# One order of attention groups for four sequences, local blocks of 32 queries, and causal masks added as matrix products

## The chip, the cores and the metric

The kernel runs on one core of one Trainium2 chip. The metric is the device time of one execution in microseconds (us), lower is better. TensorE, VectorE, ScalarE and GpSimd stand in the profile as PE (its weight loads apart, as PEld), DVE, ACT and POOL; SP issues most of the DMAs.

## The reference

Four sequences of 512 tokens with 128 features go through a global attention layer, a local attention layer, a layer norm, and a mixture of eight experts of which each token uses two. The two attentions differ in their masks only (and in how keys and values are made):

```
x = x + global_latent_attn(rmsnorm(x, norm1_w), ...)   # 16 heads of 8, 4 key/value heads
x = x + local_gqa_attn(rmsnorm(x, norm2_w), ...)
...
causal = i[:, None] >= i[None, :]                      # global
mask = (diff >= 0) & (diff < WIN)                      # local, WIN = 32 keys back
...
x = _layernorm(x + attention)
x = _layernorm(x + experts(x))       # top 2 of 8, silu(x @ gate) * (x @ up) @ down
```

The scale of one expert is the mean weight of its tokens, so the experts need the routing of all 2048 tokens before the first row can be finished. The expert part starts when every sequence has been routed.

## The kernel before

Every engine has its own program in program order, and engines wait for each other by semaphores. A sequence (b0 to b3; `it` and `u` are its two binary digits) passes six pieces of work: first-layer preparation (projection, rotation, norms, splitting q and k into two fp16 terms, transposes), global attention, second-layer preparation (normalise and transpose the outputs, project, residual, project again, rotate and so on), local attention, finish (normalise, transpose, project, residual, layer norm) and route (logits, choice of two experts, ranks, eight indirect DMAs by POOL that scatter rows to DRAM).

Attention works in groups. A group is one ScalarE exponential over 128 x 1024 scores (`probs<-ps_s`). `score` on PE fills one of two halves of `ps_s`, `exponential` on ACT turns it into one of six `probs` buffers, `value1` or `value2` on PE multiplies it with the values. PE may write scores n only when exponential n-2 is done.

- Global: 20 groups of a sequence. Two groups are a quad (all four key/value heads for the same keys). Scores are products over 32 rows of the array for two heads (L609). They are not masked; POOL sets the upper triangle of the diagonal blocks to zero after the exponential (L501), and the value products (L629) wait for that.
- Local: eight groups of a sequence, each 64 queries against 128 keys, with the keys of four heads in a zero-padded `kT2`, so that each product uses 128 rows (L615). A bias product of the same size precedes each of them (L613). One value unit per group (L645), and one copy of the outputs by ACT per two groups (L920).

The order is written out by hand: `attend` runs the groups of one sequence and one layer, and the pieces of preparation, finish and route of other sequences are put between them at numbered half-steps (`BESIDE_10 = (0, 2, 5, 5, 6, 8, 18, 19)` and so on); the same numbers are used by PE and ACT, while DVE has a list of its own. Blocks of groups follow each other as G0 G1 L0 L1 G2 G3 L2 L3 (G for global, L for local, with the number of the sequence). Beside G0 stands the first preparation of b1; beside G1 and L0 the second preparation of b0 and b1; beside L1 the finish of b0 and the first preparation of b2; beside G2 the finish of b1, first preparation of b3 and routing of b0; beside G3 the routing of b1 and second preparation of b2; beside L2 the second preparation of b3; beside L3 the finish and routing of b2. What is left of b3 comes after. A projection (L565) is fp32, and so are the transposes of outputs (L689, L697, L551, L713), the output projection (L705) and the router (L721); transposes of q and k (L580, L590) are fp16.

The expert part has 39 tiles, whose gate and up products are L832 and down products L841.

## Time and profile before

| | |
|---|---|
| median of 3 runs | 429.47 us (428.51 to 429.55) |
| profiled execution | 429.92 us |
| its span, first to last instruction | 428.2 us |
| busy: PE, DVE, ACT, POOL | 307.9, 219.5, 199.3, 130.8 us |
| mean granted TensorE clock | 0.878 of full speed |

The time of the profiled execution is 1.7 us more than its span. Full speed of the clock (1.0) is 2.4 GHz and 0.5 is 1.2 GHz. The busy time of PE contains the time in which the last product of a burst runs through the array, during which the next instruction has already started; where a price is wanted, the distance between two starts is used. In a row of a timeline, the first number is the start in the span, the second is the busy time of the whole row, and a bracket shows how long the engine had been idle and for whom it waited.

### The profile page before, as it was taken

Reading aid. Unit: us, or ns where it says so; the run is one execution under the profiler, and the core shown is the slowest. Engines: PE = TensorE matmul, PEld = TensorE weight load, DVE = VectorE, ACT = ScalarE, POOL = GpSimd, SP = SyncE. Lnnn points to the kernel's source line nnn. Section 1 sums busy time; section 2 is a strip of 40 time slices with the busy share of each in tenths; the row PEclk is TensorE's granted clock in tenths of the full one; section 3 lists DMA queues with packets and bytes.
Section 4 is the critical chain, followed back from the end, with each engine's and each line's share of the span. In section 5 each row is a group of like instructions: output and inputs, shape, how many; then the busy total and the mean of one; then the engine's idle time right before and its main releaser. Section 6 shows DMA issues by size and latency. Waiting matters only on the chain. (4 is left out here: it accounts for less than half of the span.)

```text
span 428.2 us, 8752 instructions
## 1 busy us (share of the span) xinstructions
PE 307.9 (72%) x2759; PEld 221.6 (52%) x2760; DVE 219.5 (51%) x672; ACT 199.3 (47%) x309; POOL 130.8 (31%) x176
## 2 busy tenths in 40 slices
PE   3169887887786786787777973008999999999700
PEld 2132432554554133542554643007999999999700
DVE  3845338556554556678565454821434443444335
ACT  3089798356473974388464731101332233322304
POOL 9026337000000442137760024330333333323300
PEclk9669999898996898599998997556999999999965
DMA  6999990010000000000110001062676777777263
GB/s 192 230 260 229 207 185 4 2 51 0 2 2 0 1 2 2 1 2 1 53 53 1 2 14 38 20 217 88 197 234 219 233 238 239 235 222 237 71 200 100
DMA packets 39597, 45.84 MB, mean 107 GB/s; under 512 B 3472, under 2 KB 32704, under 8 KB 39440
## 3 DMA queue, kind: packets, MB, share of 16 engines
q1 hardware_dynamic: 36640, 38.06, 34.1%
q0 software_dynamic: 2640, 7.29, 5.2%
q8 instruction: 17, 0.28, 0.3%
q10 hardware_dynamic: 288, 0.11, 0.1%
q14 instruction: 12, 0.10, 0.1%
HBM read 30.25 MB, written 15.20 MB: 106 GB/s over the span
## 5 line engine op out<-in xcount | busy, mean ns | idle before, releaser
L946 ACT ACTIVATE probs<-ps_s 128x1024 f32<-128x1024 f32 x112 | 109.3, 1024 | 38.5 <-PE ps_s L615 21.0
L501 POOL TENSOR_SCALAR_AFFINE_SELECT probs<-probs 128x512 f32<-128x512 f32 (+1 forms) x80 | 51.2, 645 | 132.0 <-ACT probs L946 131.7
L832 PE MATMUL ps_s<-by_sin,staged 128*128 128x128 f32 x624 | 78.6, 281 | 0.0
L832 PEld LDWEIGHTS ps_s<-by_sin,staged 128*128 128x128 f32 x624 | 75.1, 197 | 0.1
L529 POOL DMA_INDIRECT expert_rows<-probs,idu x39 | 37.3, 958 | 86.9 <-DVE idu L1399 73.0
L1395 DVE TENSOR_TENSOR probs<-probs,ps_s 128x512 f32<-128x512 f32 x39 | 26.8, 688 | 54.2 <-PE ps_s L832 54.2
L1032 ACT ACTIVATE probs<-ps_s 128x512 f32<-128x512 f32 x39 | 23.3, 597 | 61.9 <-PE ps_s L832 61.9
L629 PE MATMUL ps_o<-probs,v 128*32 128x256 f32 (+3 forms) x512 | 46.4, 476 | 0.9 <-POOL probs L501 0.9
L511 POOL DMA_INDIRECT routed_rows<-x,slot x32 | 31.8, 992 | 49.2 <-issue 49.2
L841 PE MATMUL ps_w<-mlp_down_sb,probs 128*128 x312 | 42.1, 278 | 0.8 <-DVE probs L1405 0.7
L609 PE MATMUL ps_s<-qT,kT 32*128 32x384 f16 (+3 forms) x256 | 30.9, 330 | 11.4 <-ACT probs L946 9.8
L841 PEld LDWEIGHTS ps_w<-mlp_down_sb,probs 128*128 128x128 f32 x312 | 37.9, 192 | 1.7 <-issue 1.2
L613 PE MATMUL ps_s<-window_sb,half_sb 128*128 128x256 f16 x128 | 30.1, 276 | 11.1 <-ACT probs L946 5.9
L609 PEld LDWEIGHTS ps_s<-qT,kT 32*128 32x128 f16 x256 | 8.0, 94 | 45.4 <-ACT probs L946 35.8
L615 PE MATMUL ps_s<-qT,kT 128*128 128x256 f16 x128 | 30.1, 276 | 0.0
L1038 ACT COPY by_sin<-ps_w 128x128 f32<-128x128 f32 x39 | 10.4, 266 | 34.9 <-PE ps_w L848 19.3
L613 PEld LDWEIGHTS ps_s<-window_sb,half_sb 128*128 128x128 f16 x128 | 12.5, 97 | 20.6 <-issue 11.9
L1405 DVE SCALAR_TENSOR_TENSOR probs<-ps_w,mean_w,by_cos 128x128 f32<-128x128 f32 x39 | 13.7, 351 | 15.4 <-PE ps_w L841 15.4
L645 PE MATMUL ps_o<-probs,v 128*32 128x256 f32 x256 | 21.1, 420 | 0.0
L580 PE MATMUL ps_w<-half_sb,qk 128*128 128x128 f16 x128 | 10.9, 255 | 13.4 <-issue 13.4
L689 PE MATMUL ps_w<-eye_sb,o_sb 128*128 128x128 f32 x96 | 14.6, 302 | 7.7 <-DVE on L1197 5.4
L629 PEld LDWEIGHTS ps_o<-probs,v 128*32 128x32 f32 x512 | 12.9, 114 | 12.1 <-issue 6.8
(187 smaller groups left out, 408.5 us busy)
## 6 DMA issues: line engine op xcount, KB each, us to landing
staged<-in_experts SPq DMA_DIRECT2D x39, 512.0 KB, 3.4
routed_rows<-pad_rows SPq DMA_DIRECT2D x8, 1139.0 KB, 19.3
by_cos<-routed_rows SPq DMA_DIRECT2D x39, 67.0 KB, 2.7
mlp_down_sb<-in_down_t POOLq DMA_DIRECT2D x1, 2048.0 KB, 15.3
v<-expert_rows SPq DMA_DIRECT2D x4, 512.0 KB, 6.2
x_in<-in_x_tok SPq DMA_DIRECT2D x4, 256.0 KB, 3.2
xT<-in_x_feat SPq DMA_DIRECT2D x4, 256.0 KB, 4.2
expert_rows<-probs,idu POOLq DMA_INDIRECT x39, 2.4
```

The source lines that it names most:

```text
L501: nc.gpsimd.affine_select(out=tri, in_=tri, compare_op=ALU.is_ge, fill=0.0, base=0, pattern=pattern, channel_multiplier=-1).then_inc(maske ...
L511: nc.gpsimd.indirect_dma_start(rows, bass.IndirectOffsetOnAxis(ap=slot[u][:, k, t:t + 1], axis=0), x1[it * HALVES + u][:, t, :], None).the ...
L529: nc.gpsimd.indirect_dma_start(parts, bass.IndirectOffsetOnAxis(ap=idu[n][:, 0:1], axis=0), ys[n], None).then_inc(placed[n], 16)
L609: last = nc.tensor.matmul(ps_s[:, g % 2, 512 * h + off:512 * h + off + width], kT1[u][rows_j, P * kt:P * kt + P], qT[u][rows_j, c, P * kt: ...
L613: nc.tensor.matmul(ps_s[:, g % 2, 256 * j:256 * j + 256], eye16, window_sb[:, 0:REP * BLK], start=True, stop=False)
L615: last = nc.tensor.matmul(ps_s[:, g % 2, 256 * j:256 * j + 256], kT2[u][:, j, BLK * n:BLK * n + P], qT[u][:, :, BLK * n:BLK * n + BLK], st ...
L629: last = nc.tensor.matmul(ps_o[32 * j:32 * j + HW, bank, P * kt:S], v1[u][:, kt, j, c % 2, :], probs[(g + j // 2) % PN][:, col:col + width ...
L832: last = nc.tensor.matmul(ps_s[:, turn % 2, col:col + P], staged[turn][:, col:col + P], xsT[turn % 2], start=True, stop=True)
L841: last = nc.tensor.matmul(ps_w[:, 1, 0:D], hid[n][:, P * f:P * f + P], mlp_down_sb[:, bass.ds(e * (FC * D) + f * D, D)], start=(f == 0), s ...
L946: nc.scalar.activation(probs[g % PN][:, :], ps_s[:, g % 2, :], ACT.Exp, scale=SCALE).then_inc(exped.sem, 1)
L1032: nc.scalar.activation(sg[n], ps_s[:, n, 0:F], ACT.Silu).then_inc(silu_ready, 1)
L1395: nc.vector.tensor_tensor(hid[n], sg[n], ps_s[:, n, F:2 * F], ALU.mult).then_inc(hid_ready, 1)
```

## The change

One list, `TIMELINE`, gives the order of all quads of all sequences and both layers, and PE, ACT and DVE all walk through it, with the side pieces at half-steps of the whole list (quad i has half-steps 2i and 2i+1). The blocks follow as G0 G1 L0 G2 L1 G3 L2, then five empty steps, L3, seven empty steps. Value products run two steps behind their scores across the borders of blocks. DVE's side pieces are cut finer and interleaved. q, k, `rot`, `on` and `oT` have buffers for each layer, and all tokens are loaded at the start.

Local attention has two quads of a sequence: blocks of 32 queries against 64 keys, two blocks stacked in the 128 partitions, with scores as products over 32 rows for two heads alternating. One bias product of 512 columns goes ahead for each head. ACT copies outputs once for each quad. Causal masks of the global layer are no longer POOL's: each diagonal block of scores gets a product of 128 columns over the full array that adds -30000 above the diagonal.

```diff
+TIMELINE = ([(0, 0, k) for k in range(10)] + [(0, 1, k) for k in range(10)] + [(1, 0, k) for k in range(2)]
+            + [(0, 2, k) for k in range(10)] + [(1, 1, k) for k in range(2)]
+            + [(0, 3, k) for k in range(10)] + [(1, 2, k) for k in range(2)] + [None] * 5
+            + [(1, 3, k) for k in range(2)] + [None] * 7)
...
+                if l == 0:
+                    for kt, c, off, width in parts1(k):
+                        for h, rows_j in heads:
+                            nc.tensor.matmul(ps_s[:, n % 2, 512 * h + off:512 * h + off + width],
+                                             kT[0][u][rows_j, PAD + P * kt:PAD + P * kt + P], qT[0][u][rows_j, c, P * kt:S],
+                                             start=(off == 0), stop=False, skip_group_check=True)
+                    for kt, c, off, width in parts1(k):
+                        for h, rows_j in heads:
+                            last = nc.tensor.matmul(ps_s[:, n % 2, 512 * h + off:512 * h + off + P], eye16, window_sb[:, P:2 * P],
+                                                    start=False, stop=True, skip_group_check=True)
+                else:
+                    each_query = eye16[:, 0:PAD].unsqueeze(1).broadcast_to((P, 512 // PAD, PAD))
+                    for h, rows_j in heads:
+                        nc.tensor.matmul(ps_s[:, n % 2, 512 * h:512 * h + 512], window_sb[:, 0:P], each_query,
+                                         start=True, stop=False, skip_group_check=True)
+                    for piece in range(4):
+                        t, par = 2 * k + piece // 2, piece % 2
+                        for half_no in range(2):
+                            keys = slice(HALF * half_no, HALF * half_no + HALF)
+                            at = P * t + HALF * half_no + PAD * par
+                            for h, rows_j in heads:
+                                col = 512 * h + P * piece
+                                last = nc.tensor.matmul(ps_s[keys, n % 2, col:col + P], kT[1][u][rows_j, at:at + HALF],
+                                                        qT[1][u][rows_j, :, at:at + PAD], start=False, stop=(piece == 3),
+                                                        skip_group_check=True)
...
+            for i, quad in enumerate(TIMELINE):
+                if quad is not None:
+                    score(2 * quads_to[quad] - 2)
+                for work in beside:
+                    work(2 * i)
+                if quad is not None:
+                    score(2 * quads_to[quad] - 1)
+                if i >= LAG and TIMELINE[i - LAG] is not None:
+                    value(quads_to[TIMELINE[i - LAG]] - 1)
+                for work in beside:
+                    work(2 * i + 1)
...
-            def masks(it, u):
-                for n in range(GROUPS[0]):
-                    g = first[0, u] + n
-                    pool.wait_ge(exped.sem, exped.at(it, g + 1))
-                    pool.sem_inc(pool_passed, 1)
-                    tri, pattern = diagonals(g, n // 2)
-                    nc.gpsimd.affine_select(out=tri, in_=tri, compare_op=ALU.is_ge, fill=0.0, base=0,
...
-BESIDE_10 = (0, 2, 5, 5, 6, 8, 18, 19)
...
+SECOND = {0: (15, 24, 26, 28, 29, 31, 34, 38, 39), 1: (35, 48, 50, 53, 54, 56, 59, 62, 63),
+          2: (59, 72, 74, 76, 77, 79, 82, 86, 87), 3: (83, 92, 93, 94, 95, 96, 98, 100, 101)}
```

The nine numbers of `SECOND` are: copy of the first half of global outputs, turning them, turning the normalised ones, output projection, turning x2, projection, root of the norms, turning queries, turning keys.

On PE, inside G0 (quads 4 to 7 of b0, beside the first preparation of b1), before the change; L609 are scores, L629 values, L580 and L590 the transposes of b1's queries and keys:

```order
L629 MATMUL ps_o<-probs,v_0 32x512 x4
L609 MATMUL ps_s<-qT,kT_0 128x128 x2
L609 MATMUL ps_s<-qT,kT_0 128x384 x2
L609 MATMUL ps_s<-qT,kT_0 128x128 x2
L609 MATMUL ps_s<-qT,kT_0 128x384 x2
L629 MATMUL ps_o<-probs,v_0 32x128 x4
L629 MATMUL ps_o<-probs,v_0 32x384 x4
L580 MATMUL ps_w<-half_sb,qk_1 128x128 x16
L609 MATMUL ps_s<-qT,kT_0 128x256 x4
```

The same place after the change, where L581 are scores, L586 the causal products and L621 values:

```order
L621 MATMUL ps_o<-probs,v_0 32x128 x4
L621 MATMUL ps_o<-probs,v_0 32x384 x4
L581 MATMUL ps_s<-qT_0,kT_0 128x128 x2
L581 MATMUL ps_s<-qT_0,kT_0 128x384 x2
L586 MATMUL ps_s<-window_sb,half_sb 128x128 x4
L556 MATMUL ps_w<-half_sb,qk_1 128x128 x16
L581 MATMUL ps_s<-qT_0,kT_0 128x128 x2
L581 MATMUL ps_s<-qT_0,kT_0 128x384 x2
L586 MATMUL ps_s<-window_sb,half_sb 128x128 x4
L621 MATMUL ps_o<-probs,v_0 32x256 x8
```

Each group's scores got a burst of two or four causal products behind them, and the transposes of b1's queries stand two and a half steps earlier.

On DVE, the second preparation of b1 and what comes behind it, before the change (L1143 to L1157 split and copy q, k and v, L1162 and L1169 take the turned queries and keys, L1193 and L1197 normalise b0's local outputs):

```order
L1143 COPY qk_1<-qk_1 128x4x16x8 x2
L1144 COPY qk_1<-qk_1 128x4x4x8
L1145 COPY qk_1<-qk_1 128x4x4x8
L1155 TENSOR_TENSOR v_1<-raw,inv 128x4x4x8
L1156 COPY v_1<-v_1 64x4x4x8
L1157 COPY v_1<-v_1 64x3x4x8
L1162 COPY qT<-ps_w 128x4x256
L1169 COPY kT_1<-ps_w 32x512 x4
L1193 RECIPROCAL rden<-ps_w 128x16 x2
L1197 TENSOR_TENSOR on<-ps_w,rden 128x128 x2
```

The same preparation after the change, from the row behind its last value copy on; L1117 copies b2's first global outputs, L1147 to L1160 are b0's residual and statistics, and L1110 and L1112 take b1's turned queries and keys:

```order
L1117 COPY o_sb_0<-ps_o 128x512
L1147 TENSOR_TENSOR z<-ps_w,x_both 128x512
L1150 BN_STATS stats<-z 128x6 x4
L1154 TENSOR_TENSOR ln_s<-stats 128x4
L1155 TENSOR_TENSOR ln_s<-stats 128x4
L1156 TENSOR_TENSOR ln_s<-stats 128x4
L1157 TENSOR_SCALAR ln_s<-ln_s 128x4
L1158 TENSOR_TENSOR ln_s<-ln_s 128x4
L1159 TENSOR_SCALAR ln_s<-ln_s 128x4
L1160 SCALAR_TENSOR_TENSOR ln_s<-ln_s 128x4
L1110 COPY qT_1<-ps_w 128x4x256
L1112 COPY kT_1<-ps_w 128x512
```

Pieces of other sequences now stand inside the preparation, between the split of q and k and the copies of what PE turned, where before the whole preparation ran in one piece; the keys are one copy instead of four.

## Rows read from the trace of the kernel before

**Rows 1.** The page: the span and section 1, busy time by engine.

```profile
span 428.2 us, 8752 instructions
PE 307.9 (72%) x2759; PEld 221.6 (52%) x2760; DVE 219.5 (51%) x672; ACT 199.3 (47%) x309; POOL 130.8 (31%) x176
```

**Rows 2.** Busy time of each engine in six stretches, with granted clock.

```profile
core 0: us, PE busy (x) PEld busy (x) DVE busy (x) ACT busy (x) POOL busy (x), PEclk, DMA share, GB/s
22.00:48.00 26.00, 21.49 (x204) 8.45 (x204) 12.47 (x25) 22.69 (x28) 11.83 (x20) 0.84 1.20 238
48.00:76.00 28.00, 22.12 (x223) 9.99 (x224) 15.34 (x30) 22.54 (x28) 13.43 (x21) 0.98 0.63 115
76.00:136.00 60.00, 45.51 (x424) 29.65 (x422) 34.36 (x99) 31.40 (x46) 0.42 (x1) 0.93 0.03 10
136.00:206.00 70.00, 54.04 (x506) 25.66 (x506) 44.33 (x136) 47.44 (x62) 28.43 (x42) 0.85 0.01 3
206.00:232.00 26.00, 19.89 (x182) 12.98 (x183) 16.16 (x37) 15.04 (x21) 13.07 (x14) 0.93 0.12 38
232.00:254.00 22.00, 18.74 (x183) 12.71 (x182) 10.41 (x54) 11.62 (x17) 0.70 (x1) 1.00 0.01 2
```

**Rows 3.** Groups of instructions by line: ACT's exponentials and output copies, POOL's masks.

```profile
L946 ACT ACTIVATE probs<-ps_s 128x1024 f32<-128x1024 f32 x112 | 109.3, 1024 | 38.5 <-PE ps_s L615 21.0 <-PE ps_s L609 17.1
L501 POOL TENSOR_SCALAR_AFFINE_SELECT probs<-probs 128x512 f32<-128x512 f32 (+1 forms) x80 | 51.2, 645 | 132.0 <-ACT probs L946 131.7
L920 ACT COPY o_sb<-ps_o 128x512 f32<-128x512 f32 x16 | 9.3, 582 | 9.9 <-PE ps_o L645 9.9
```

**Rows 4.** Timeline in G0: first score, a run of exponentials, PE later.

```profile
22.55 0.61 PE L609 MATMUL ps_s<-qT,kT 32*128 32x512 f16 x2 [0.72 <-ACT qT L910]
...
32.98 11.26 ACT L946 ACTIVATE probs<-ps_s 128x1024 f32<-128x1024 f32 x12 [0.65 <-PE ps_s L609]
...
42.46 0.39 PE L609 MATMUL ps_s<-qT,kT 32*128 32x128 f16 x4 [0.20 <-ACT probs L946]
42.78 1.07 PE L629 MATMUL ps_o<-probs,v 128*32 128x128 f32 x16
43.79 1.07 PE L580 MATMUL ps_w<-half_sb,qk 128*128 128x128 f16 x16
44.79 0.39 PE L609 MATMUL ps_s<-qT,kT 32*128 32x256 f16 x4
```

**Rows 5.** Timeline of PE in L0: a projection, values, one group of scores, values.

```profile
89.14 1.54 PE L565 MATMUL ps_w<-wqkv,xT 128*128 128x192 f32 x8
90.61 0.64 PE L645 MATMUL ps_o<-probs,v 128*32 128x256 f32 x8
91.18 0.28 PE L613 MATMUL ps_s<-window_sb,half_sb 128*128 128x256 f16 x1
...
92.16 0.64 PE L645 MATMUL ps_o<-probs,v 128*32 128x256 f32 x8
```

**Rows 6.** Timeline of the second preparation of b3: DVE, then the first score of L3.

```profile
206.63 1.42 DVE L1179 COPY o_sb<-ps_o 128x512 f32<-128x512 f32 x2
217.51 0.83 DVE L1113 TENSOR_TENSOR by_cos<-raw,rope_sb 128x640 f32<-128x640 f32 x1 [2.91 <-ACT raw L896]
228.47 0.69 DVE L1162 COPY qT<-ps_w 128x1024 f16<-128x1024 f16 x1 [0.93 <-PE ps_w L580]
229.82 1.77 DVE L1169 COPY kT<-ps_w 32x512 f16<-32x512 f16 x4 [0.65 <-PE ps_w L590]
231.85 0.27 PE L613 MATMUL ps_s<-window_sb,half_sb 128*128 128x256 f16 x1 [1.50 <-DVE kT L1169]
```

**Rows 7.** Timeline of PE at the end of attention and the start of the experts.

```profile
251.80 1.07 PE L689 MATMUL ps_w<-eye_sb,o_sb 128*128 128x128 f32 x8
252.79 0.64 PE L645 MATMUL ps_o<-probs,v 128*32 128x256 f32 x8
...
290.56 0.45 PE L848 MATMUL ps_w<-eye_sb,by_cos 128*128 128x128 f32 x1 [15.88 <-DMA by_cos<-routed_rows]
```

More of the change, by code:

```diff
@@ L194, in events, with prep_events @@
             return [[Event(sems[u], per1 + per2, l * per1, start) for u in range(HALVES)] for l in range(2)]
+        def prep_events(name, per, start=0):
+            sems = [sem(f"{name}{u}") for u in range(HALVES)]
+            return [[Event(sems[u], per, l * PASSES * per, start) for u in range(HALVES)] for l in range(2)]
         rope_sb = sb("rope_sb", [P, 2, 2, QT, HD // 2])
@@ new lines, in score @@
+            def score(n):
+                l, b, k = ORDER[n // 2]
+                it, u = divmod(b, HALVES)
+                if k == 0 and n % 2 == 0:
+                    for event in (qT_a, qT_b, kT_ready):
+                        pe.wait_ge(event[l][u].sem, event[l][u].at(it, 1))
+                pe.wait_ge(exped.sem, exped.at(0, max(n - 1, 0)))
+                heads = [(h, slice(HW * (2 * (n % 2) + h), HW * (2 * (n % 2) + h) + HW)) for h in range(2)]
+                if l == 0:
[23 more added lines that the diff above has]
+                                                        skip_group_check=True)
+                last.then_inc(scores, 1)
@@ L682, in turn_outputs @@
+                last.then_inc(pv.sem, 1)
+                if ends:
+                    o[bank].lend(o_out[l][u], it, (k // 5 if l == 0 else k) + 1)
+                    uses[0] += 1
+            def turn_outputs(it, l, u):
+                for n in range(2):
                     pe.wait_ge(o_out[l][u].sem, o_out[l][u].at(it, (2, n + 1)[l]))
-                    w[n % 2].wait_free(pe)
+                    w[n].wait_free(pe)
                     for k in range(4):
@@ L1341, in _, with first_layer, work @@
-            residual2(chain, last, 1)
-            take_logits(chain, last, 1)
-            choose(chain, last, 1)
-            place(chain, last, 1)
-            add_weights(chain, last, 1)
+            chain = Chain(dve, dve_own, base=own.n)
+            def first_layer(b, steps):
+                it, u = divmod(b, HALVES)
+                def work(n):
+                    if n == steps[0]:
+                        rotate(chain, it, 0, u)
+                        mean_squares(chain, it, 0, u)
+                    if n == steps[1]:
+                        scale(chain, it, 0, u)
+                        scale_values(chain, it, 0, u)
+                    if n == steps[2]:
+                        copy_heads(chain, it, 0, u)
+                return work
@@ new lines, in finish, with work, route @@
+            def finish(b, steps):
+                it, u = divmod(b, HALVES)
+                def work(n):
+                    if n == steps[2]:
+                        normalise(chain, it, 1, u)
+                    if n == steps[4]:
+                        residual2(chain, it, u)
+                    if n == steps[5]:
+                        first_result(chain, it, u)
+                return work
+            def route(b, steps):
+                it, u = divmod(b, HALVES)
+                def work(n):
+                    if n == steps[0]:
+                        take_logits(chain, it, u)
+                        choose(chain, it, u)
+                    if n == steps[1]:
+                        take_ranks(chain, it, u)
+                        place(chain, it, u)
+                        add_weights(chain, it, u)
+                return work
@@ L1346, in _ @@
+            beside = ([second_layer(b, SECOND[b]) for b in range(B)] + [first_layer(b, FIRST[b]) for b in range(1, B)]
+                      + [finish(b, FINISH[b]) for b in range(B)] + [route(b, ROUTE[b]) for b in range(B)])
+            for n in range(len(ALONE)):
+                first_layer(0, ALONE)(n)
+            for n in range(2 * len(TIMELINE)):
+                for work in beside:
+                    work(n)
             after_loop = chain.base + chain.n
```

597 lines of the change are left out of this document (229 added, 368 removed).

## The prediction

> **What bounds the kernel now.** I read the page first, then the windows by stage, the groups by line, and the timelines of single stretches. The page shows no engine that is full over the span: PE is busy 72% of it, and part of that is the expert stage [rows 1]. So the question is stage by stage. Attention lasts from the first score of G0 at 22.55 [rows 4] to the last value product of L3, which starts at 252.79 [rows 7]. The windows [rows 2] show three kinds of stretch in it. In G0 and G1 (22 to 76) ACT is busy 22.7 of 26 and 22.5 of 28 us: exponentials run one behind the other, twelve in 11.26 us, 0.94 each [rows 4], and PE has short waits for them. In L0 and L1 (76 to 136) nobody is full: PE 45.5 of 60, DVE 34.4, ACT 31.4. There a chain through all engines (turn, normalise, project, rotate, split, turn) sets the pace, with only eight exponentials per local block to fill it. In G2 and G3 (136 to 206) PE has 54.0 of 70 at a granted clock of 0.85, ACT 47.4, DVE 44.3: pieces of three sequences wait for each other. POOL's masks look heavy, 51.2 us in all, but POOL waits 131.7 us for ACT [rows 3]. They are no bound of their own.
>
> Then the chain alone decides: b3's global outputs are copied at 206.63, and its first local score starts at 231.85, 25.2 us later [rows 6]. L3 takes 21.4 us from there to the end of its values (252.79 + 0.47), and from there to the first transpose of the experts at 290.56 [rows 7] it is 37.3 us of finish, routing, scatter and loading. The experts and the last norm follow, and the change leaves them alone, as it does the routing chain.
>
> **The change in work.** For PE I add starts to starts. One group of global scores takes 0.32 us (42.46 to 42.78), the values of a quad 1.01, sixteen fp16 transposes 1.00 [rows 4]. A projection takes 1.47, local values of a group 0.57 and local scores of a group 0.98 [rows 5]. Eight fp32 records take 0.99 [rows 7]. A sequence before: 20 x 0.32 + 10 x 1.01 + 8 x (0.98 + 0.57) = 28.9 us for attention, and for the side pieces two projections 2.9, two times queries and keys 2.5, the outputs turned 3.0, and normalised, projected, x2, x1, router and ranks 5.2 by eights of 0.99, 13.6 in all. Together 42.5 us.
>
> After the change, local attention has four groups. Each has two bias products of 512 columns and sixteen score products of 128 columns. The bias costs 0.44 us by the local rows (eight products of 256 columns in 0.98, less 0.1 for the start of a burst). The sixteen lie between 0.5 us, if two heads run side by side as in the global rows, and 1.0, if they run singly as the transposes do. I take 1.3 for a group and burst. The values are two quads of 1.0. So 7.2 us instead of 12.4, 5.2 less.
>
> The **causal products** have no row of their own. There are 64 in a sequence (two or four behind each of 20 groups). Nearest are the fp16 transposes, the same size and type over the full array, 0.0625 each: 4.0 us for a sequence. A lower end is nothing less than that, since no row shows such a product cheaper. The upper end comes from how the array changes over: two products of 512 columns side by side take 0.32, eight of 256 in a row take 0.98, and both fit with 0.11 for 256 columns and 0.1 for the start of a burst; and a product is busy 0.17 longer (0.28 against 0.11) than the distance to the next [rows 4, 5]. If each burst waits for the last product to run out, 20 x 0.17 = 3.4 us come on top. I take 5.0, for a burst's start half hidden.
>
> So a sequence has 28.9 - 12.4 + 7.2 + 5.0 = 28.7 for attention, and 12.6 for side pieces (outputs of the local layer are turned in half as many products). 41.3 instead of 42.5: **PE's load hardly changes.** ACT loses four of 28 exponentials, 3.8 us, and two of four output copies of 0.58 [rows 3], together 5 us a sequence, or 20 us; but ACT is not the bound outside G0 and G1, and there exponentials stay 20 per block. A quad's exponentials take 1.88, and its PE work grows from 1.65 to 1.01 + 0.64 + 0.5 = 2.15 us, so PE becomes the bound in the global blocks. POOL's masks go, and with them the wait of values for them, which is off the path since values lag two quads.
>
> The Trainium skill (TensorEngine Tiling, Key Properties) says that changing the tiling mode, not just the tile, drains TensorE. The rows agree so far as a burst's start costs 0.1 us beyond its columns. By the rule each burst of causal products would pay at both ends: 80 bursts x 2 x 0.1 = 16 us, where I have 4 in, and the sum would be 12 us longer.
>
> **The change in packing.** The gain must come from order. I count PE's work up to the last value product of G3. Before: four times 16.5 for G0 to G3, 24.8 for L0 and L1, first preparations of b1 to b3 8.2, second ones of b0 to b2 17.1, two finishes 6.9, two routes 3.4: 126 us in 184 us (22.55 to 206.6), packed 1.46 to 1. After, by the new list: 4 x 21.5, L0, L1 and the scores of L2 19.6, the same side pieces 8.2 + 17.1 + 4.9 + 3.4: 139 us. Waits that I can name on top:
> - start of G0 at a clock of 0.84 [rows 2]: 2 us;
> - ACT's side copies, 2 to 3 us at a time, with only two halves of scores: 1.5 in each global block, 6 us;
> - the second preparation: projection and turning of queries are 7 half-steps apart (31 and 38). PE has 3.5 x 2.15 + 1.5 = 9 us of work there, but the piece on DVE and ACT from rotating (217.51) to the copy of turned queries (228.47) lasts 11 us [rows 6], less 1.0 for the turning itself and with some 2.5 ahead for projection and copies. PE stands 3.5 us, three times: 10.5 us;
> - residual behind another sequence's split on DVE, about 2 us twice, and statistics of b0 between split and key copy 1.5: 5.5 us;
> - kT of a local block copied one half-step ahead of its first score, 0.7 three times: 2 us.
>
> Together 26, so 165 us, packed 1.19, and G3's last value ends near 187.7 instead of 206.6: **19 us gained.**
>
> From there b3's chain again: 25.2, less 0.7 (the first half is copied earlier), less 1.3 (one key copy instead of four in 1.77 us [rows 6]), plus 1.5 for b2's residual on DVE, plus 2.8 since PE, with five empty steps, may fall to the lower clock, at which its 5.7 us of the chain would double: I take half. 27.5 us, **2.3 lost**. L3 then: four groups of scores 5.2, b2's router pieces 2.4 and ranks 2.7 between them, two value quads 2.0: 12.3 instead of 21.4, **9.1 gained**. The rest, 37.3 us to the experts, stays, and so do they.
>
> Sum: 18.9 - 2.3 + 9.1 = 25.7 us. Against the profiled execution (429.9, of which 428.2 is span) that is 404.2. The profiled run lies 0.5 above the median, so I predict **404 us**.
>
> **Rivals.**
> - *Well packed.* If the four sequences' pieces cover each other's chains (packing 1.07, waits of 10 us instead of 26) and a local group costs 1.0, the gain is 16 + 4 us more: 384. For it: DVE has its pieces finer, and it is no longer beside POOL's masks; nothing is full in rows 2. Against it: the 7 half-steps for an 11 us piece.
> - *As loosely packed as before.* Strict order on four engines may bring G1 to G3 waits as in 136 to 206 [rows 2], where PE had some 48 us of work by my prices in 70. At 1.3 to 1 the 139 us become 181, G3 ends at 203.5, and only 3 us are gained there: 420. The drain rule above leads to the same place, 416.
> - *The causal products serialise* (slower). If each waits for the product ahead of it, which writes the same columns of `ps_s`, it costs not 0.0625 but what one is busy from start to end, some 0.22 (0.0625 and the 0.17 of the array's depth). Then 256 x 0.16 = 41 us come on top, against 26 gained: 404 + 41 - 4 (the burst starts in my sum) = 441. It decides from 0.10 us extra a product on. Against it: L615 adds to what L613 has just written into the same columns, and eight of them in 0.98 leave no room for such a wait [rows 5].
> - *No gain*: the packing of 1.46 stays as a whole, so 139 us take 203, G3 ends 19 us later than before, and the shorter L3 gives back 9: 437. The places where PE stood in L0 and L1 would all have to return.
>
> **How the numbers follow.** Forecast (392 to 414): 0.50. Well packed, below 392: 0.23. Loosely packed, 414 to 428: 0.18. Within 0.3% (1.3 us), which is about what a measurement of this kernel can tell from no change: 0.02. Slower by either of the last two: 0.07. So faster 0.91, same 0.02, slower 0.07. The range 381 to 421 leaves out about 0.05 below and 0.13 above.
>
> **What the profile will show.** Right or wrong step by step: the distance between starts of causal products, 0.06 (price) or 0.2 (serialised), and of the first one behind a score burst; a new local group, 1.0 to 1.5 us from first bias to last score; the distance between quads in G0 and G2, 2.15 us (PE bound) or 1.9 (ACT); waits of PE for `split_ready` ahead of the queries' transposes, 3.5 us in G1 to G3; the last G3 value near 188, L3's first score near 215, its last value near 227, the first expert transpose near 265. The prediction is wrong if PE's clock is at its lower level through long parts of attention, if experts slow down, or if the causal bursts cost more than 0.4 us each.

## The result: 424.7 us, a gain of 1.3% where 6% was predicted

The changed kernel takes 424.73 us (median of 10 runs, 420.31 to 427.46), the kernel before in the same rounds 429.51 (426.43 to 433.42): ratio 0.987, interval 0.983 to 0.991. An execution can be in one of two states, a fast or a slow one: ratios, here and below, are formed from the fast runs, medians and ranges from all. I had said 404, range 381 to 421, so the median lies above the range. The profiled execution took 420.54 us, 418.7 of it span. The page and a table of windows, cut at the first score of G0, L0, L1, L2 and L3, L3's last value and the first transpose of the experts:

```profile
PE 306.6 (73%) x3015; PEld 218.3 (52%) x3016; DVE 203.5 (49%) x648; ACT 180.3 (43%) x285; POOL 77.3 (18%) x100
```

```profile
core 0: us, PE busy (x), PEclk, DMA share, GB/s
22.29:87.17 64.88, 57.61 (x589) 0.94 0.78 154
87.17:141.34 54.17, 45.17 (x492) 0.87 0.00 1
141.34:193.07 51.73, 43.73 (x481) 0.87 0.04 12
193.07:230.16 37.09, 22.38 (x257) 0.84 0.05 16
230.16:245.77 15.61, 12.81 (x154) 0.51 0.01 3
245.77:283.00 37.23, 7.00 (x40) 0.59 0.26 91
283.00:418.70 135.70, 111.84 (x975) 0.92 0.59 196
```

Against [rows 2] POOL has little left to do and ACT is lighter, but PE's granted clock is no better, and in L3 it is 0.51 where it was 1.00. From the start of attention to the end of G3's last value, after and then before:

```profile
22.30:202.80 180.50, 155.22 (x1682) 0.89 0.29 59
```

```profile
22.55:206.60 184.05, 143.16 (x1354) 0.90 0.28 55
```

I had 165 us here: 139 of work, 26 of waits. The waits are right (180.5 less 155.2 is 25.3), and the new order did shorten them: before they were 40.9 (184.05 less 143.16). But PE is busy 12 us longer than before, so that only 3.6 us are left of 15.6, and its busy time is 16 us above my 139. PE's prices show why it is not the work. Groups by line answer to [rows 3], and the timeline of one burst of causal products in G1, of L0, and of G2 before and behind a wait, to [rows 5]:

```profile
L887 ACT ACTIVATE probs<-ps_s 128x1024 f32<-128x1024 f32 x96 | 95.6, 1022 | 56.6 <-PE ps_s L586 35.9
L586 PE MATMUL ps_s<-window_sb,half_sb 128*128 128x128 f16 x256 | 30.1, 233 | 0.0
```

```profile
51.99 0.28 PE L586 MATMUL ps_s<-window_sb,half_sb 128*128 128x128 f16 x2
52.20 1.07 PE L621 MATMUL ps_o<-probs,v 128*32 128x128 f32 x16
...
87.17 0.59 PE L591 MATMUL ps_s<-half_sb,window_sb 128*128 128x512 f16 x2 [0.72 <-DVE kT L1112]
88.04 0.61 PE L591 MATMUL ps_s<-half_sb,window_sb 128*128 128x512 f16 x2
...
93.01 0.28 PE L586 MATMUL ps_s<-window_sb,half_sb 128*128 128x128 f16 x2
93.14 1.52 PE L541 MATMUL ps_w<-wqkv,xT 128*128 128x192 f32 x8
...
96.14 0.39 PE L581 MATMUL ps_s<-qT,kT 32*128 32x128 f16 x4
96.46 0.40 PE L586 MATMUL ps_s<-window_sb,half_sb 128*128 128x128 f16 x4
...
101.10 1.08 PE L629 MATMUL ps_o<-probs,v 128*32 128x128 f32 x32 [3.02 <-DVE o_sb L1117]
102.11 0.61 PE L581 MATMUL ps_s<-qT,kT 32*128 32x512 f16 x2
102.65 0.39 PE L586 MATMUL ps_s<-window_sb,half_sb 128*128 128x128 f16 x2
102.84 1.91 PE L647 MATMUL ps_w<-eye_sb,o_sb 128*128 128x128 f32 x8
104.69 0.61 PE L581 MATMUL ps_s<-qT,kT 32*128 32x512 f16 x2
...
109.49 0.40 PE L586 MATMUL ps_s<-window_sb,half_sb 128*128 128x128 f16 x4
109.82 1.07 PE L621 MATMUL ps_o<-probs,v 128*32 128x128 f32 x16
...
112.12 1.06 PE L621 MATMUL ps_o<-probs,v 128*32 128x512 f32 x8
113.12 1.16 PE L666 MATMUL ps_w<-wo_sb,oT 128*128 128x128 f32 x8
```

A whole local group takes 0.87 (87.17 to 88.04). Behind the wait of 3.02 us, eight fp32 transposes take 1.85 (102.84 to 104.69, the next score) instead of 0.99 [rows 7]: half rate. PE's waits from 22 to 262 us, each with its sum, how often, and the longest. Of the first, 5.6 us lie behind G3, in b3's chain:

```profile
PE ps_w L658 <- DVE on L1134: 8.2, 3, 5.6
PE ps_o L629 <- DVE o_sb L1117: 6.3, 2, 3.2
...
PE ps_w L556 <- issue: 2.8, 2, 2.2
```

The second line is a wait that I had not named. The second value quad of a local block needs a bank of `ps_o`, and the bank holds the last half of the global outputs just finished. VectorE copies it at half-step 48 (b1) and 72 (b2), four steps after it is complete, and behind b3's rotation and mean squares at the first of the two places:

```profile
98.14 0.68 DVE L1064 TENSOR_REDUCE ms<-xsq 128x4 f32<-128x512 f32 x1
98.73 0.81 DVE L1065 TENSOR_REDUCE ms<-sq 128x80 f32<-128x640 f32 x1
...
100.26 0.69 DVE L1117 COPY o_sb<-ps_o 128x512 f32<-128x512 f32 x1
```

### The profile page after: what moved, and what is told of

Read it like the earlier page. It is cut to its first block, busy times and chain, and to the rows that moved or that the text cites. A ratio compares the mean times of both kernels' runs of the same rounds, so it can differ in the third digit from the quotient of the medians.

```text
span 418.7 us, 9030 instructions
## 1 busy us (share of the span) xinstructions
PE 306.6 (73%) x3015; PEld 218.3 (52%) x3016; DVE 203.5 (49%) x648; ACT 180.3 (43%) x285; POOL 77.3 (18%) x100
## 4 chain that ended last, share of the span: by engine, by line
PE 32%; DVE 8%; issue 5%; DMA 3%; POOL 3%; ACT 2%; SPq 0%; ACTq 0%; DVEq 0%; POOLq 0%
PE ps_s L791 17%; PE ps_w L800 9%; POOL routed_rows L494 3%; PE ps_w L782 1%; PE ps_o L629 1%; DMA routed_rows<-x,slot 1%; DMA v<-expert_rows 1%; ACT x_in L1008 1%; DMA by_cos<-routed_rows 1%; PE ps_s L591 1%; PE ps_w L682 1%; DVE stats L1398 1%; DMA expert_rows<-probs,idu 1%; DVE x_in L1396 1%; PE ps_s L600 0%
## 5 line engine op out<-in xcount | busy, mean ns | idle before, releaser
L887 ACT ACTIVATE probs<-ps_s 128x1024 f32<-128x1024 f32 x96 | 95.6, 1022 | 56.6 <-PE ps_s L586 35.9
L791 PE MATMUL ps_s<-by_sin,staged 128*128 128x128 f32 x624 | 77.2, 278 | 0.0
L621 PE MATMUL ps_o<-probs,v 128*32 128x256 f32 (+3 forms) x512 | 47.2, 477 | 0.0
L581 PE MATMUL ps_s<-qT,kT 32*128 32x512 f16 (+3 forms) x256 | 34.3, 328 | 4.8 <-ACT probs L887 4.0
L586 PE MATMUL ps_s<-window_sb,half_sb 128*128 128x128 f16 x256 | 30.1, 233 | 0.0
L1056 DVE TENSOR_TENSOR by_cos<-raw,rope_sb 128x640 f32<-128x640 f32 x8 | 6.6, 825 | 40.5 <-ACT raw L855 40.5
L581 PEld LDWEIGHTS ps_s<-qT,kT 32*128 32x128 f16 x256 | 8.6, 94 | 33.4 <-ACT probs L887 17.6
L586 PEld LDWEIGHTS ps_s<-window_sb,half_sb 128*128 128x128 f16 x256 | 15.2, 101 | 20.3 <-issue 20.3
L556 PEld LDWEIGHTS ps_w<-half_sb,qk 128*128 128x128 f16 x128 | 9.0, 111 | 16.9 <-issue 13.5
L541 PE MATMUL ps_w<-wqkv,xT 128*128 128x192 f32 x64 | 15.0, 387 | 2.7 <-DMA xT<-in_x_feat 1.9
L629 PE MATMUL ps_o<-probs,v 128*32 128x128 f32 x256 | 11.7, 345 | 6.3 <-DVE o_sb L1117 6.3
L869 ACT COPY qT<-ps_w 128x1024 f16<-128x1024 f16 x8 | 8.1, 1012 | 18.6 <-PE ps_w L556 18.6
```

Source lines behind the costliest of these rows:

```text
L556: last = nc.tensor.transpose(bank[:, 256 * c + P * t:256 * c + P * t + P], flat[:, 2 * n + t, P * c:P * c + P], eye16)
L581: nc.tensor.matmul(ps_s[:, n % 2, 512 * h + off:512 * h + off + width], kT[0][u][rows_j, PAD + P * kt:PAD + P * kt + P], qT[0][u][rows_j, ...
L586: last = nc.tensor.matmul(ps_s[:, n % 2, 512 * h + off:512 * h + off + P], eye16, window_sb[:, P:2 * P], start=False, stop=True, skip_grou ...
L621: last = nc.tensor.matmul(ps_o[32 * j:32 * j + HW, bank, P * kt:S], v1[u][:, kt, j, c % 2, :], probs[(2 * q + j // 2) % PN][:, col:col + w ...
L629: last = nc.tensor.matmul(ps_o[32 * j:32 * j + HW, bank, P * piece:P * piece + P], v2[u][:, piece % 2, 2 * k + piece // 2, j, :], probs[(2 ...
L791: last = nc.tensor.matmul(ps_s[:, turn % 2, col:col + P], staged[turn][:, col:col + P], xsT[turn % 2], start=True, stop=True)
```

## The experiments

Fourteen kernels, each beside runs of the kernel before. The table has the profiled execution cut at the same five places (first scores of G0, L0, L1, L2, L3, first expert transpose), then the median of all runs and the ratio to before.

| kernel | G0 to L0 | to L1 | to L2 | to L3 | to experts | median | ratio (interval) |
|---|---|---|---|---|---|---|---|
| changed | 64.88 | 54.17 | 51.73 | 37.09 | 52.84 | 424.7 | 0.987 (0.983, 0.991) |
| changed again | 70.17 | 54.17 | 51.71 | 37.08 | 52.96 | 424.9 | 0.988 (0.985, 0.992) |
| copies early | 67.42 | 46.61 | 47.41 | 38.97 | 53.38 | 415.2 | 0.966 (0.962, 0.971) |
| two waits filled | 66.36 | 49.60 | 49.16 | 40.68 | 53.58 | 421.9 | 0.985 (0.980, 0.990) |
| b2 late | 67.37 | 52.81 | 50.27 | 35.78 | 58.90 | 426.1 | 0.993 (0.987, 0.998) |
| chain filled | 70.50 | 54.16 | 51.72 | 40.66 | 51.35 | 427.0 | 0.992 (0.986, 0.998) |
| no causal | 62.59 | 52.83 | 50.48 | 38.14 | 54.51 | 421.0 | 0.970 (0.961, 0.979) |
| POOL masks | 64.83 | 56.00 | 50.63 | 39.46 | 52.92 | 426.3 | 0.994 (0.990, 0.998) |
| copies early, b2's residual late | 65.62 | 51.15 | 49.31 | 38.22 | 54.72 | 416.3 | 0.966 (0.959, 0.973) |
| copies early, rest filled | 65.66 | 47.69 | 46.87 | 40.49 | 51.31 | 415.2 | 0.966 (0.959, 0.972) |
| copies early, ranks late | 64.83 | 51.10 | 49.29 | 39.47 | 52.91 | 417.5 | 0.966 (0.961, 0.970) |
| copies early, second preparations early | 67.39 | 50.47 | 46.59 | 36.47 | 54.01 | 417.6 | 0.973 (0.969, 0.977) |
| copies early, ranks late, second preparations early | 70.40 | 51.53 | 47.02 | 36.47 | 54.11 | 418.1 | 0.976 (0.971, 0.980) |
| all waits filled | 64.91 | 54.94 | 51.43 | 38.85 | 50.83 | 423.9 | 0.983 (0.978, 0.989) |
| copies early, no causal | 62.38 | 47.92 | 47.37 | 40.68 | 53.35 | 414.8 | 0.958 (0.952, 0.964) |

Where medians and ratios differ I go by the ratios, which set each kernel against the one before in its own rounds.

**The same program again**, and **the wait taken away or only filled.**

> The changed kernel unaltered, on the chip and in the rounds of these three, as their measure: 424 to 426. Its profile says which of PE's half-clock stretches come back in every execution (behind the waits of 3.0 and 3.2 us, by the theory of the clock) and which do not.

> The second half of a sequence's global outputs is copied out of ps_o by VectorE at half-steps 44 and 68 for b1 and b2 (right after the value products that fill it), not at 48 and 72. In the changed kernel PE waits 3.0 us and 3.2 us for these two copies ahead of the second value quad of L0 and L1, and then runs 6 to 7 us at half clock behind each. Theory CLOCK: a wait costs its own length and, behind it, the half-clock stretch (7 us busy there, so 3.5 us of work lost); both waits go and both stretches with them, 2 x (3 + 3.5) = 13 us less. Rival WAIT: the time is only that of the waits, and something else is late right behind them (the queries' split of b3 and b2 on VectorE); the gain is 0 to 6 us and the half-clock stretches move to the next wait. I expect 5 to 9 us less than the changed kernel's 424.7 (ratio to the kernel before about 0.97), since the copy of 0.7 us only changes places with the 4 us of rotation, and the first ranks of b0 stand behind it at the second place.

```diff
-                    if n == steps[1]:
+                    if n == COPIED[b]:
                         copy_global(it, u, 1)
+                    if n == steps[1]:
                         normalise(chain, it, 0, u)
...
+COPIED = {0: 24, 1: 44, 2: 68, 3: 92}
```

> PE's order, all waits and all other engines stay as in the changed kernel; ahead of the same two waits (second value quad of L0 and of L1) PE runs 12 products of 512 columns into a bank that nobody reads, some 2.6 us in the 3.0 and 3.2 us of waiting. Theory CLOCK: the half-clock stretches of 7 us behind these waits go away although the waits stay, and 2 x 3.5 us come back: 4 to 7 us less than the changed kernel. Rival: the work behind the waits is not on the path (ScalarE's exponentials of 1.9 us for a quad set it) or the clock falls for another reason than the pause; then the time does not change, or grows by under 1 us where a fill is longer than the wait.

```diff
+            def fill(count, where):
+                each = eye16[:, 0:PAD].unsqueeze(1).broadcast_to((P, 512 // PAD, PAD))
+                for _ in range(count):
+                    nc.tensor.matmul(where, window_sb[:, 0:P], each, start=True, stop=True, skip_group_check=True)
+
+            def fill_side(count):
+                if count:
+                    w[0].wait_free(pe)
+                    fill(count, ps_w[:, 0, :])
...
                 if begins:
+                    if l == 1 and k == 1 and b in (0, 1):
+                        fill_side(12)
                     o[bank].wait_free(pe)
```

The timeline of PE at this place, first with the copies early, then with the wait filled:

```profile
89.97 0.59 PE L591 MATMUL ps_s<-half_sb,window_sb 128*128 128x512 f16 x2 [0.72 <-DVE kT L1112]
...
100.81 1.08 PE L629 MATMUL ps_o<-probs,v 128*32 128x128 f32 x32
...
109.83 1.16 PE L666 MATMUL ps_w<-wo_sb,oT 128*128 128x128 f32 x8
```

```profile
88.87 0.59 PE L604 MATMUL ps_s<-half_sb,window_sb 128*128 128x512 f16 x2 [0.72 <-DVE kT L1127]
...
99.62 2.75 PE L526 MATMUL ps_w<-half_sb,window_sb 128*128 128x512 f16 x12
102.70 1.08 PE L644 MATMUL ps_o<-probs,v 128*32 128x128 f32 x32 [0.33 <-DVE o_sb L1132]
...
111.72 1.16 PE L681 MATMUL ps_w<-wo_sb,oT 128*128 128x128 f32 x8
```

From these values to b1's output projection the same products take 12.02 us in the changed kernel (101.10 to 113.12), 9.02 with the wait gone and 9.02 with it filled. That is the clock alone: 3.0 us behind a wait of 3.0. From L0's first score to the projection it is 25.95, 19.86 and 22.85: of 6.1 us gained half is the wait and half the clock. The other two kernels that are the same program up to there, with b2's residual or the ranks late, have 19.85 and 19.86 again. Over L0 to L2 filling gives 7.1 us in its profile and taking away 11.9, of which more below.

The repeated profile and the one with the chain filled have L0 to L2 again to 0.03 us. But b2 late, also the same program up to there, has 52.81 and 50.27 where they have 54.17 and 51.7. Behind the same wait the clock came back sooner, and the same products took 10.56 us:

```profile
104.03 1.93 PE L629 MATMUL ps_o<-probs,v 128*32 128x128 f32 x32 [3.02 <-DVE o_sb L1117]
...
114.59 1.16 PE L666 MATMUL ps_w<-wo_sb,oT 128*128 128x128 f32 x8
```

So one wait of 3.0 us cost 3.0 us behind it in three profiles and 1.5 in a fourth. G0 to L0 differs by 5.3 between the two profiles of the changed kernel (granted clock 0.88 against 0.94).

With the two waits filled, 3.6 us of the 7.1 go again from L2 to L3 (granted clock 0.67). The median gains 3 us, but by the ratios (0.985, against 0.987 and 0.988) no gain is shown. With the copies early the median gains 9.6 and the ratio 2.1%, which is 9 us: the upper end of what I expected, and less than theory CLOCK's 13. The theory holds for the place, and the WAIT rival's later wait (2.24 us ahead of b2's queries, with the half clock behind it) is there too.

**Filling every wait.**

> The changed kernel with extra products of 512 columns, read by nobody, in four waits of PE: 22 ahead of the turning of b2's normalised outputs (a wait of 5.6 us), 7 ahead of b3's keys (1.9), 2 ahead of L3's first score (0.7), 7 ahead of b2's ranks (1.9). Theory CLOCK: L3 ran at a granted clock of 0.51, so its 15.6 us (first score to last value) contain 3 to 4 us that only the clock costs, and the chain ahead of it another 0.5 to 1; with the waits filled L3 is at the full clock, as in the kernel before (1.00), and takes 12 to 13 us: 3 to 5 us less than the changed kernel. Rival: L3's length comes from its waits (router pieces and ranks of b2 between scores and values), and the products are not on the path: no change.

> The early copies again, and products of 512 columns read by nobody in the waits that are left: 5 ahead of each turn of global outputs, 9 ahead of the turn of b2's queries for the local layer (a wait of 2.2 us behind which the granted clock was 0.5 from 178 to 193), 24 in the 5.6 us wait of b3's chain, 7 ahead of its keys, 3 ahead of L3's first score and 7 ahead of b2's ranks. This time those of the chain go to the score banks, which are free there; in the earlier run they stood behind the wait they were to fill, and the chain grew by 3.6 us. Theory CLOCK: L2 with its scores 2 to 4 us shorter, L3 (first score to last value, 15.6 at half clock) 3 us shorter: 5 to 7 us less than 415. Rival: in L3 and the chain PE is not what the end waits for, and products that overrun a wait cost what they gain: 0 to 2 us.

> The changed kernel's order with nothing moved, and products read by nobody in all the waits that can take them: 12 ahead of the second value quads of L0 and L1, 5 ahead of each turn of global outputs, 9 ahead of b2's local queries, 24, 7 and 3 in b3's chain, 7 ahead of b2's ranks. Theory: the clock is what my sum left out, and once the stretches behind the two 3 us waits and the one behind b2's split (187 to 191, and those in L2) are at full speed, G3's last value comes 9 to 12 us earlier and the time falls to 413 to 417, though all waits stay. Rival: the clock falls a few us later at another short wait, as with the two fills alone (421.9): 419 to 423, and what counts is to have fewer waits, not filled ones.

The edits are the same products at the places named. In the first run the 22 in b3's chain missed the wait. The bank they write is given back by the very normalisation that PE waits for, so they ran after it, partly at half rate, and this chain says nothing of the clock:

```profile
225.31 7.67 PE L526 MATMUL ps_w<-half_sb,window_sb 128*128 128x512 f16 x22 [4.74 <-DVE on L1155]
```

L3 to the experts, however, is 1.5 to 2.0 us shorter in all three runs. The second run filled the chain's wait (24 products in 5.34 us at 206.34), and still the clock fell near 216, behind waits of 0.67 and 1.3: it gains nothing over early copies alone, and L2 to L3 is 1.5 us longer. All waits filled and none removed: 423.9 (ratio 0.983, against 0.987 and 0.988 with intervals that overlap), just above the rival's 419 to 423 and far from the theory's 413 to 417. In its L0 the clock no longer falls at 101 but at 116, at a wait of 1.60 where it fell in the changed kernel too, and again at 137 at a wait of 2.21. From L0 to L2 the granted clock is 0.90 instead of 0.87. Useless products bought the clock at one place, and the next short wait lost most of it.

How much chance is in that is seen in the runs with early copies. Three of them are the same program up to half-step 98. The stretch L0 to L1, first as in the table's third row, then with b2's residual late:

```profile
89.97:136.58 46.61, 40.67 (x492) 0.96 0.01 2
```

```profile
88.35:139.50 51.15, 43.91 (x492) 0.88 0.01 2
```

4.5 us lie between two executions of the same instructions, 3.2 of them in PE's busy time. In the second the clock fell at a wait of 1.60 us at 113.8 and at one of 2.20 at 134.3, in the first only behind one of 1.61 at 126.2. The third, with the ranks late, is like the second (51.10). So the 11.9 us above are the lucky end: in the other two profiles of this program L0 to L2 is 5.4 and 5.5 us shorter than in the changed kernel, less than the one profile with filled waits shows. That taking the waits away is better than filling them rests on the ratios (0.966 against 0.985), not on these windows.

**The chain of b3, and the pieces of b2 in it.**

> Turning, normalising and projecting of b2's local outputs and its residual move from half-steps 97 to 102 to 102 to 105, behind the first local score of b3, and b2's routing from 104, 106 to 107, 112. In the changed kernel VectorE works 218.49 to 220.19 on b2's normalisation and 225.56 to 228.09 on its residual and statistics inside the chain of b3, on the chain that ended last (4.2 us), and a projection of b2 holds the bank that the queries' turn waits for. Theory: the chain of b3 from copied outputs to the first local score shortens from 27.4 by 4 to 5 us, and b2's routing has room behind it, because its scatter on POOL lies 10 us ahead of b3's: 3 to 5 us less in all. Rival: b2's pieces only move into L3 and the tail, where b3's finish then waits for them on VectorE, and its routing and scatter end as late as now: 0 to 1 us. A second rival: PE is emptier still in the chain and runs at half clock through all of L3 as before, so nothing else comes back.

```diff
-FINISH = {... 2: (94, 95, 97, 98, 99, 102), ...}
-ROUTE = {... 2: (104, 106), ...}
+FINISH = {... 2: (94, 95, 102, 103, 104, 105), ...}
+ROUTE = {... 2: (107, 112), ...}
```

> The early copies of the second halves of global outputs (which gave 415.2) and one thing more: b2's local projection on PE and its residual and statistics on VectorE move from half-steps 98, 99 to 101, behind the turning of b3's keys. They held VectorE for 2.5 us (z and statistics at 225.56 to 228.09) inside b3's chain, and the second half of the queries' turning waited 1.3 us for the bank. Theory: b3's chain from turned outputs to first local score, 25.7 us in the changed kernel, becomes 22.5 to 24, and since b2's normalisation stays where it is, b2's routing is late by no more than 1 us, so the tail from L3's first score to the experts keeps its 53 us: 2 to 3 us less than 415. Rival, as in the run where all of b2's finish was moved: the tail grows by what the chain loses, no change.

In the changed kernel VectorE does b2's finish between rotation and split of b3:

```profile
218.49 0.36 DVE L1132 RECIPROCAL rden<-ps_w 128x32 f32<-128x32 f32 x1
...
220.19 0.24 DVE L1045 SCALAR_TENSOR_TENSOR t_a<-inv,ms 128x84 f32<-128x84 f32 x1
...
225.56 0.69 DVE L1147 TENSOR_TENSOR z<-ps_w,x_both 128x512 f32<-128x512 f32 x1
```

With b2 late the chain from turned outputs (206.92) to L3's first score (228.96) is 22.0 us instead of 25.7, 3.7 less, near the theory's 4 to 5. But b2's routing then stands in b3's way, and the way to the experts grows by 6.1. The first rival, and worse by its median (1 us later; the ratio is 0.993 against 0.987, and the intervals overlap). Moving the residual alone gives 0.7 in the chain and costs 1.3 behind it. As I read these two runs, the chain's length is no loss in itself, because VectorE has that work to do before the experts start.

> The early copies (415.2) and b2's ranks moved from half-step 106 to 110, behind the two value quads of L3. In L3 the values wait for the ranks in PE's order, and the ranks for VectorE's choice of experts of b2 (a wait of 1.9 us; values start at 235.12, though the exponentials of the first quad ended near 230 and the last scores at 232.9). Theory: L3 from first score to last value, 15.7 us there, loses 2.3 us, and VectorE places b2 while PE turns b3's outputs: 2 us less than 415.2. It says how much of L3's miss is order and how much is the clock. Rival: VectorE's placing of b2 (2.4 us) now stands between b3's turned outputs and their normalisation and gives it all back: no change.

Here `ROUTE[2]` is (104, 110). L3's last value ends 12.6 us after its first score (227.04 to 239.65), against 15.6 in the changed kernel and 15.8 with early copies. That is near my 12.3 for L3, though mostly at half clock (a local group takes 1.51 there, 227.04 to 228.55, instead of 0.87). And it is worth nothing: PE now waits 2.8 us for the normalisation of b3, behind b2's placing, and L3 to the experts is 52.9 as before. The rival held.

> The early copies, and the second preparations of b1 and b2 two half-steps earlier in their whole length (copied second half at 44 and 68, turning of the outputs at 46 and 70 instead of 48 and 72, and so on), which the early copies allow. Ahead of L2 PE stands 2.2 us for the split of b2's queries, since its ten global groups are used up. Theory: L1's and L2's first scores come 1 to 4 us earlier, the waits of 2.2 us and of 1.6 us shrink, and with them half-clock stretches (183 to 193): 3 to 5 us less than 415.2. Rival: a chain moved ahead runs into b3's first preparation (half-steps 44 to 54) and b0's finish on VectorE and waits there instead: 0 to 1 us.

> Early copies, b2's ranks behind L3's values and the second preparations of b1 and b2 two half-steps earlier, all together. If the three act in different stretches (theory), the gains add: 408 to 411. If the tail or a low clock takes them back (rival), it is no faster than the better of the two: 412 to 415.

The second preparations began earlier and stood longer:

```profile
130.07 1.86 PE L556 MATMUL ps_w<-half_sb,qk 128*128 128x128 f16 x16 [4.34 <-DVE on L1134]
```

417.6 and, with the ranks late too, 418.1 (ratio 0.976, 0.971 to 0.980): slower than early copies alone by 0.7 and 1.0% in the ratio, with intervals that overlap or touch at their ends. L2 to L3 is 2.5 us shorter there; the wait of 4.3 us ahead of b1's queries eats it.

**The causal row.**

> The changed kernel without the causal products: global groups get no bias and nothing masks them (a part of the computation is left out). Its time says what the row of bias products costs. Theory PE BOUND: a quad takes 2.3 us of PE in the changed kernel (scores 0.64, two bursts of causal products 0.2 or 0.33 each, values 1.0, and what lies between them) and falls to what ScalarE's two exponentials need, 1.9 us; 40 quads less 0.4 us are 16 us, less what the side pieces and waits take anyhow: 8 to 16 us less than the changed kernel. Rival HIDDEN: the waits of the side chains (5 of them over 1.5 us) stay where they are in number of half-steps and only get longer, and PE, emptier, is longer at half clock: 0 to 5 us.

> One part of the change undone: the causal mask is again an affine_select of POOL on the exponentials' output, value products wait for it, and the row of bias products is gone; common order and 32-query local blocks stay. All scatters of POOL stand behind its last mask. Theory: the masks of 0.64 and 0.42 us for a group fit beside exponentials of 0.94 and values lag two quads, so PE gains the same as without any mask, and the time is that of the kernel without causal products within 2 us. Rival: POOL's masks were what made the order of before loose (value products waited for them 3.5 us and POOL holds each quad some 1 us longer, which the lag of two quads must cover); then it is slower than the one without masks by 5 us or more, near or above the changed kernel's 424.7.

> The early copies (415 to 417) without the causal products (this part of the computation is left out). Left out of the changed kernel alone they gave 4 to 7 us of their 20. Theory: they were hidden because the waits for the copies of the second halves end when VectorE is done, however early PE arrives; with those gone, PE's work counts for more: 8 to 12 us less, 404 to 409. Rival: the other waits (b2's split, outputs of b1) take the place of those two, and they cost the same 4 to 7 us as before: 409 to 412.

Without the causal products, some 20 us of PE's work, the ratio falls from 0.988 to 0.970, which is 8 us, in medians 4; with early copies from 0.966 to 0.958, which is 3 us, in medians 0.3. The 0.970 is weakly known, as it rests on two of six runs. By the median the first run is HIDDEN (0 to 5), by the ratio it is at the edge of PE BOUND (8 to 16); in the second the theory (8 to 12) is wrong. Either way most of the work is hidden. The windows from L0 to L2 in that run show what takes the place of the work:

```profile
84.97:132.89 47.92, 38.78 (x428) 0.89 0.01 1
132.89:180.26 47.37, 38.69 (x417) 0.82 0.04 13
```

PE has less to do, waits longer and runs the rest at a lower clock (0.89 and 0.82, against 0.96 and 0.88). With POOL's masks back the waits for the second halves grow to 4.05 and 3.53 us, and it is 5 us slower than without masks and within 1.6 of the changed kernel, as its rival said. So of the 1.3% that the change gained, order and local blocks alone bring 0.6% (the run with POOL's masks), and the row of bias products the rest, though the two intervals (0.990 to 0.998, 0.985 to 0.992) overlap.

## Why the prediction was wrong, step by step

- **Packing, the step that failed.** "Waits that I can name on top, together 26" was right as a sum (25.3 idle) and lacked what PE loses to its clock while it is busy. I took 2 us for that, in G0 alone. The stretch has a mean of 0.89, which with levels of 1.0 and 0.5 is 39 us at half clock; PE is busy in nearly all of them (38, in windows of 1 us), so the clock costs about 19 us (an estimate from these windows), and 155 less 19 is 136. By my prices it should be 139, and with the local groups (5 less) and the causal bursts (2 more) at what they cost, 136. The kernel before lost nearly as much: 0.90 over 184 us, 17 us by the same estimate, and 143 less 17 is 126, my 126. I carried that loss inside the factor 1.46 for the kernel before and left it out for the one after. 15 of the 16 us by which the profiled run missed the forecast are here: G3's last value ends at 202.8, not 187.7. My own list of signs had named it ("if PE's clock is at its lower level through long parts of attention"); the sum did not price it.
- **The list of waits.** The split of queries was to cost 10.5 us and cost 2.8 (the row with "issue"), at most 4.2 with all waits ahead of these transposes. In its place stood 6.3 for `ps_o` and what the keys and outputs waited for. Right sum by luck, wrong places, and the place is what one can mend: 9.6 us of the median lay in two numbers.
- **Prices.** A burst of four causal products takes 0.33 us (109.49 to 109.82), one of two 0.21 ahead of values (51.99 to 52.20) and 0.13 ahead of a projection (93.01 to 93.14), so up to 5.6 us a sequence, where I had 5.0. A quad with four products a group takes 2.30 (109.82 to 112.12), and two of five quads have two products, which gives 2.2 over all, near the 2.15. A local group takes 0.87, not 1.3, and the four blocks are 7 us cheaper than priced, 5 of them up to G3. The causal products do not serialise.
- **The drain rule** (the Trainium skill, TensorEngine Tiling, Key Properties) would have charged each burst at both ends, 12 us more. The starts agree with it, but at one end only: where the next product changes the tiling, a burst takes 0.08 us more than its columns (0.21 and 0.33, against 0.13 and, from 63.75 to 63.99, 0.24 where the next uses the full array too). The score burst ahead takes the 0.32 that it took before the change (96.14 to 96.46), so each causal burst adds one change, at most 80 x 0.08 = 6 us where I had 4 in. The time came out near the rule's 416, by another cause.
- **Chain of b3**: 27.4, predicted 27.5, in part by luck: b2's pieces in it, priced at 1.5, gave back 3.7 when they were moved.
- **L3**: 15.6 instead of 12.3. The ranks between scores and values are the larger part by one run, and the clock 1.5 to 2.0 us by three; the first is given back behind it.
- **Rest**: 37.2 as predicted. Experts 135.7 instead of 137.6, but 138.1 in the repeated profile.
- **Rivals.** "As loosely packed as before" came true in size: 181 us for the 139, 420 in all, against 180.5 and 420.5, but not by its mechanism: it told of long waits, and the waits fell from 40.9 to 25.3. I gave it 0.18 because I looked for it in a longer list of waits. The price of "no gain" was added up wrongly: the chain's 2.3 us come on top, so it should have been 442 and not 437.
- The median (424.7) lies 4 above the profiled run. Of 7.7 us between its two profiles (420.54 and 428.23) 5.3 are in G0 and G1, where the clock differs, and 2.4 in the experts; which of them the median run had is not shown.

The Trainium skill (TensorE: Matmul & The Clock Gate, What's actually happening) puts the penalty of the warm-up ramp below 1% of a typical kernel span and calls it run-variable. Most of the 19 us of 419 here (4.5%) is no such ramp: it comes from falls of the clock in the middle of the kernel, behind waits. That the clock differs between executions of one program agrees: 5.3 us in G0 and G1.

## What to carry to other kernels

Price a wait of TensorE at its length plus what the clock takes behind it: here half as much to as much again behind a wait of 3.0 us, and about 19 us beside 25 us of waits up to G3. When a forecast replaces a measured packing factor by a list, put the granted clock on the list. Look for a slot that frees a buffer four steps late before looking for work to save: two numbers gave 2.1%, and leaving out 20 us of products gave 0.8 to 1.8%. Do not fill waits with useless products and expect the time back; here the next short wait took it, and the gain of 0.2 to 0.5% is within the noise.

## What was not expected of the hardware

The clock fell behind waits as short as 1.6 us, in some executions and not in others of the same program; behind waits of 3.0 us it fell each time, but came back after different times (12.02 and 10.56 us for the same products). And the granted clock of a window can be wrong. In the profile with early copies the first stretch reads 1.00, while the products run at half rate until 39 us:

```profile
22.55:89.97 67.42, 60.73 (x588) 1.00 0.83 148
```

```profile
35.54 1.94 PE L621 MATMUL ps_o<-probs,v 128*32 128x128 f32 x16
...
39.41 1.07 PE L621 MATMUL ps_o<-probs,v 128*32 128x512 f32 x8
```

The Trainium skill (TensorE: Matmul & The Clock Gate, Seeing it yourself) warns that the clock events of a trace can be unreliable, and this agrees. The distance between starts is the surer reading.

The best kernel found is the one with early copies: 415.2 us, 0.966 of before (0.962 to 0.971). What stays open is which waits of 1.6 us cost the clock in an execution, and so where its 412.6 to 419.8 come from.
